# Symmetric squarings, packed windows and an early layer norm outside the loop, with the last two networks' steps interleaved

### What is the reference?

```python
lam = eigvalsh(L)[-1] + 1e-8                       # largest eigenvalue of the 256 x 256 matrix adj
h = relu(LN((2 * L / lam - I) @ x @ Wc + bc)); x1 = h + x
x2 = LN(x1 + attention(x1, mask=adjacency, heads=4) @ Wo + bo)
x  = LN(x + LN(x2 + gelu(x2 @ W1 + b1) @ W2 + b2))          # network 0
h = relu(BN(A_hat @ x @ W1.T + b1))                # BN: statistics over all 32 * 256 rows
x  = LN(x + BN(h @ W2.T + b2))                     # network 1
r = attention(x, bias=alpha * adj) @ Wo + bo + x
x  = LN(x + r + gamma * (adj @ r - r) * is_parent)          # network 2, "the second GNN"
h = relu(adj @ (x @ Wg0 + bg0)); h = relu(adj @ (h @ Wg1 + bg1))
for p in 1, 2, 3, 4:                               # windows of p neighbouring nodes
    h[:, p-1::p] = LSTM_p(windows of p rows of h)  # p steps; the last hidden state replaces the window's last row
x  = LN(x + h)                                     # network 3
```

### Which lines change?

Outside the loop four things are changed. (1) A squaring computes the upper blocks of the symmetric product alone, and gets the lower block from a transpose that sits among the filling matmuls. (2) `aff` and the first chunk of `mm2` begin with a piece of 256 columns, and the batch norms' scale and shift take fewer VectorE operations. (3) For windows of 3 and 4 nodes GpSimd copies the inputs of the later steps into packed tiles (`near`), which TensorE reads. (4) Of the four classes of rows (node index modulo 4) three are final before the fourth pass's last step: they are turned back, added, normalised and stored while the last units run. The result of network 2 goes through DRAM (`kept`), to come back in that order (`Xq`), in place of GpSimd's copy into `X`. Besides, `ORDER_D` interleaves the steps of the four own batches. In the diff, the passing of `between` and `late` down to the filling products is cut, and so are declarations and counts of semaphores.

```diff
@@ -35,10 +35,13 @@
 CH = 512
 NCH = B * N // CH
 OWNCH = OWN * N // CH
+PIECES = [(0, N), (N, CH)] + [(c * CH, (c + 1) * CH) for c in range(1, NCH)]
 STREAMS = 2
 SB = OWN // STREAMS
 SKIP = 4
+LAST = SKIP - 1
 GATES = 4
+CLOSED = [3, 4]
 EPS = 1e-5
...
@@ -103,21 +106,21 @@
 
 ORDER_D = {
     "PE": [("x", 0), ("x", 1), ("x", 2), ("x", 3), ("zt", 0), ("zt", 1), ("zt", 2), ("zt", 3), ("yt", 0), ("yt", 1),
-        ("yt", 2), ("yt", 3), ("qk", 0), ("qk", 1), ("qk", 2), ("qk", 3), ("s", 0), ("s", 1), ("s", 2), ("s", 3),
-        ("v", 0), ("v", 1), ("v", 2), ("v", 3), ("p", 0), ("p", 1), ("p", 2), ("p", 3), ("pv", 0), ("pv", 1),
-        ("pv", 2), ("pv", 3), ("g", 0), ("g", 1), ("g", 2), ("g", 3), ("a0", 0), ("a0", 1), ("a0", 2), ("a0", 3),
-        ("u0", 0), ("u0", 1), ("u0", 2), ("u0", 3), ("u1", 0), ("u1", 1), ("u1", 2), ("u1", 3), ("a1", 0), ("a1", 1),
+        ("qk", 0), ("yt", 2), ("qk", 1), ("yt", 3), ("qk", 2), ("s", 0), ("qk", 3), ("s", 1), ("s", 2), ("v", 0),
+        ("s", 3), ("v", 1), ("v", 2), ("v", 3), ("p", 0), ("p", 1), ("p", 2), ("p", 3), ("pv", 0), ("pv", 1),
+        ("pv", 2), ("pv", 3), ("g", 0), ("g", 1), ("g", 2), ("g", 3), ("a0", 0), ("a0", 1), ("a0", 2), ("u0", 0),
+        ("a0", 3), ("u0", 1), ("u0", 2), ("u0", 3), ("u1", 0), ("u1", 1), ("u1", 2), ("u1", 3), ("a1", 0), ("a1", 1),
         ("a1", 2), ("a1", 3)],
-    "ACT": [("z", 0), ("z", 1), ("z", 2), ("z", 3), ("yt", 0), ("yt", 1), ("yt", 2), ("yt", 3), ("qk", 0), ("qk", 1),
-        ("qk", 2), ("qk", 3), ("s", 0), ("s", 1), ("s", 2), ("s", 3), ("p", 0), ("p", 1), ("p", 2), ("p", 3),
-        ("a0", 0), ("a0", 1), ("a0", 2), ("a0", 3), ("u0", 0), ("u0", 1), ("u0", 2), ("u0", 3), ("sig", 0),
+    "ACT": [("z", 0), ("z", 1), ("z", 2), ("z", 3), ("yt", 0), ("yt", 1), ("qk", 0), ("yt", 2), ("qk", 1), ("yt", 3),
+        ("qk", 2), ("s", 0), ("qk", 3), ("s", 1), ("s", 2), ("s", 3), ("p", 0), ("p", 1), ("p", 2), ("p", 3),
+        ("a0", 0), ("a0", 1), ("a0", 2), ("u0", 0), ("a0", 3), ("u0", 1), ("u0", 2), ("u0", 3), ("sig", 0),
         ("a1", 0), ("a1", 1), ("a1", 2), ("a1", 3)],
-    "DVE": [("zt", 0), ("zt", 1), ("zt", 2), ("zt", 3), ("n5", 0), ("n5", 1), ("n5", 2), ("n5", 3), ("s", 0),
-        ("s", 1), ("s", 2), ("s", 3), ("v", 0), ("v", 1), ("v", 2), ("v", 3), ("wo", 0), ("wo", 1), ("wo", 2),
-        ("wo", 3), ("g", 0), ("g", 1), ("g", 2), ("g", 3), ("n6", 0), ("n6", 1), ("n6", 2), ("n6", 3), ("u0", 0),
+    "DVE": [("zt", 0), ("zt", 1), ("n5", 0), ("zt", 2), ("n5", 1), ("zt", 3), ("n5", 2), ("n5", 3), ("s", 0),
+        ("s", 1), ("s", 2), ("v", 0), ("s", 3), ("v", 1), ("v", 2), ("v", 3), ("wo", 0), ("wo", 1), ("wo", 2),
+        ("wo", 3), ("g", 0), ("g", 1), ("n6", 0), ("g", 2), ("n6", 1), ("g", 3), ("n6", 2), ("n6", 3), ("u0", 0),
         ("u0", 1), ("u0", 2), ("u0", 3), ("u1", 0), ("u1", 1), ("u1", 2), ("u1", 3)],
     "POOL": [("zt", 0), ("zt", 1), ("zt", 2), ("zt", 3), ("yt", 0), ("yt", 1), ("yt", 2), ("yt", 3), ("g", 0),
-        ("g", 1), ("g", 2), ("g", 3), ("n6", 0), ("n6", 1), ("n6", 2), ("n6", 3)]}
+        ("g", 1), ("g", 2), ("g", 3)]}
 UNIT, SECOND, STAGGER = 3, 1.4, 1.5
 
 
...
@@ -153,12 +156,13 @@
         steps[name](b)
 
 
-def by_clock(units, halves):
+def by_clock(units, halves, after=()):
 
     at = []
     for s in range(STREAMS):
         start = STAGGER * s
         at += [(start + UNIT * u + SECOND * half, 1, s, f, (u, s)) for u in range(units) for half, f in halves]
+        at += [(start + UNIT * u + SECOND, 2, s, f, (s,)) for u, f in after]
     for _, _, _, step, which in sorted(at, key=lambda x: x[:3]):
         step(*which)
 
...
@@ -248,13 +252,15 @@
         mv = [sb(f"mv{k}", [P, J, 2]) for k in range(NLN)]
         ve = [sb(f"ve{k}", [P, J]) for k in range(NLN)]
         rs = [sb(f"rs{k}", [P, J]) for k in range(NLN)]
-        bnE, mvE, veE, rsE = ([sb(f"{n}{s}", [P, SB * J] + k) for s in range(STREAMS)] for n, k in
+        bnE, mvE, veE, rsE = ([sb(f"{n}{s}", [P, SKIP] + k) for s in range(STREAMS)] for n, k in
                               [("bnE", [6]), ("mvE", [2]), ("veE", []), ("rsE", [])])
         scratch = sb("scratch", [P, 2 * B + 1])
         bnH = sb("bnH", [P, HC, B // 2, 6])
...
@@ -331,7 +337,10 @@
         tc = [sb(f"tc{s}", [P, CH]) for s in range(2)]
         ht = [sb(f"ht{s}", [P, CH]) for s in range(2)]
         ig = [sb(f"ig{s}", [P, CH]) for s in range(2)]
-        u7 = [sb(f"u7_{s}", [P, SB * J, D]) for s in range(STREAMS)]
+        near = [{(p, st): sb(f"near{s}_{p}{st}", [P, SB * (N // p)]) for p in CLOSED for st in range(1, p)}
+                for s in range(STREAMS)]
+        u7 = [sb(f"u7_{s}", [P, SKIP, D]) for s in range(STREAMS)]
+        Xq = [sb(f"Xq{s}", [P, SKIP, D]) for s in range(STREAMS)]
 
 
         bank = [ctx.enter_context(nc.psum_tensor(f"bank{i}", [P, 512], F32)) for i in range(8)]
...
@@ -473,11 +489,19 @@
 
             bodies("SP", {"ldx": ldx})
 
+            for b in range(OWN):
+                sp.wait_ge(dc["x6"], b + 1)
+                sp.dma_start(kept.rearrange("b (j p) d -> b p j d", p=P)[b], x6[b][:]).then_inc(s_kept[b // SB], 16)
+            by_fours = "(s b) (m q) d -> s (b m) q d"
             for s in range(STREAMS):
-                sp.wait_ge(e_["y"], s + 1)
-                sp.dma_start(out.rearrange("(q b) (j p) d -> q p (b j) d", b=SB, p=P)[s], u7[s][:])\
-                  .then_inc(st_out, 16)
-            sp.wait_ge(st_out, 16 * STREAMS)
+                sp.wait_ge(s_kept[s], 16 * SB)
+                sp.dma_start(Xq[s][:], kept.rearrange(by_fours, b=SB, q=SKIP)[s]).then_inc(s_near[s], 16)
+            for n_, part_ in enumerate([slice(0, LAST), slice(LAST, SKIP)]):
+                for s in range(STREAMS):
+                    sp.wait_ge(e_[s]["y"], n_ + 1)
+                    sp.dma_start(out.rearrange(by_fours, b=SB, q=SKIP)[s][:, part_, :], u7[s][:, part_, :])\
+                      .then_inc(st_out, 16)
+            sp.wait_ge(st_out, 16 * 2 * STREAMS)
 
         @block.gpsimd
         def _(g):
@@ -588,15 +612,19 @@
             def gg(b):
                 rstd(4 + OWN + b, dc["st6"], b, gc["rs6"])
 
-            def n6(b):
-                g.wait_ge(dc["x6"], b + 1)
-                g.tensor_copy(X[:, b, :, :], x6[b][:]).then_inc(gc["save"], 1)
-
-            own_batches("POOL", {"zt": zt, "yt": n5, "g": gg, "n6": n6})
-
-            for s in range(STREAMS):
-                g.wait_ge(e_["st"], s + 1)
-                root(rsE[s][:], mvE[s][:, :, 1], veE[s][:], SB * J).then_inc(e_["rs"], 1)
+            own_batches("POOL", {"zt": zt, "yt": n5, "g": gg})
+
+            for p in CLOSED:
+                for st in range(1, p):
+                    for s in range(STREAMS):
+                        g.wait_ge(L_dve[s]["h"], UNITS.index((p, 0)))
+                        g.tensor_copy(shaped(near[s][p, st], p), windows(s, p, st)).then_inc(L_pool[s], 1)
+
+            for n_, part_ in enumerate([slice(0, LAST), slice(LAST, SKIP)]):
+                for s in range(STREAMS):
+                    g.wait_ge(e_[s]["st"], n_ + 1)
+                    root(rsE[s][:, part_], mvE[s][:, part_, 1], veE[s][:, part_], part_.stop - part_.start)\
+                        .then_inc(e_[s]["rs"], 1)
 
         @block.scalar
...
@@ -617,11 +645,14 @@
             for k in range(SQUARINGS):
                 if k in NORMALISED:
                     a.wait_ge(s_mats, NORM[k])
-                for m in range(J):
-                    a.wait_ge(s_sq, SQUARED[k][m])
-                    scale = inv[:, NORMALISED.index(k) + 1, 1:2] if k in NORMALISED else 1.0
-                    e = a.activation(Pw[(k + 1) % 2][:, m, :], (Sb, Pb)[k % 2][m][:, 0:N], ACT.Copy, scale=scale)
-                e.then_inc(s_sqe, 1)
+                dst, bk = Pw[(k + 1) % 2], (Sb, Pb)[k % 2]
+                scale = inv[:, NORMALISED.index(k) + 1, 1:2] if k in NORMALISED else 1.0
+                a.wait_ge(s_sq, SQUARED[k][0])
+                a.activation(dst[:, 0, :], bk[0][:, 0:N], ACT.Copy, scale=scale).then_inc(s_upper, 1)
+                a.wait_ge(s_sq, SQUARED[k][1])
+                a.activation(dst[:, 1, P:N], bk[1][:, P:N], ACT.Copy, scale=scale)
+                a.wait_ge(s_sq, SQUARED[k][2])
+                a.activation(dst[:, 1, 0:P], bk[0][:, 0:P], ACT.Copy).then_inc(s_sqe, 1)
                 y, u = pre_turn(k)
                 evacuate_pre(y, u)
             a.wait_ge(s_const, 16 * NLOADS)
...
@@ -712,15 +743,15 @@
 
             a.wait_ge(bnorm, SC_H)
 
-            def aff(c, par):
+            def aff(a_, z_):
 
                 for k in range(HC):
-                    x = H[k].rearrange("p (c n) -> p c n", c=NCH)[:, c, :]
+                    x = H[k][:, a_:z_]
                     e = a.activation(x, x, ACT.Relu, bias=shH[:, k, 0:1], scale=scH[:, k, 0:1])
                 e.then_inc(B_["aff"], 1)
 
-            for c in range(NCH):
-                aff(c, c % 2)
+            for a_, z_ in PIECES:
+                aff(a_, z_)
             a.wait_ge(bnorm, SC_O)
```

(171 more changed lines are left out.)

### What did one profiled run look like?

How to read it: one execution, slowest core, us unless ns; L and a number is a source line. 1 busy time by engine, 2 the same in 40 slices (tenths; PEclk the granted TensorE clock), 3 DMA queues, 4 the chain that set the end, 5 groups by cost and what they waited for, 6 DMA issues and landing times.

```text
span 624.9 us, 14072 instructions; the slowest of 8 cores (619.0 to 624.9 us)
## 1 busy us (share of the span) xinstructions
PE 567.3 (91%) x4462; PEld 453.7 (73%) x4462; DVE 408.7 (65%) x1694; ACT 435.5 (70%) x1196; POOL 229.3 (37%) x451
## 2 busy tenths in 40 slices
PE   4999799889999999999999999999974897999993
PEld 3899788667777777877877877877753345976882
DVE  5521534788889889889889889778754344544435
ACT  1433376888988888989989989989841943547552
POOL 1212443274474374364364364454243004020001
PEclk9989999999999999999999999999997798899987
DMA  8930000011011011011011011000000000000001
GB/s 259 323 96 1 2 2 2 3 35 35 2 36 35 3 35 36 2 36 36 2 36 35 2 35 36 2 2 2 1 2 1 0 1 1 1 0 1 1 2 34
DMA packets 14008, 18.28 MB, mean 29 GB/s; under 512 B 880, under 2 KB 10864, under 8 KB 13296
## 3 DMA queue, kind: packets, MB, share of 16 engines
q1 hardware_dynamic: 13936, 17.40, 9.0%
HBM read 16.87 MB, written 0.52 MB: 28 GB/s over the span
## 4 chain that ended last, share of the span: by engine, by line
PE 61%; DVE 6%; issue 3%; POOL 3%; ACT 2%; POOLq 0%; DVEq 0%; ACTq 0%
PE bank L1115 7%; PE bank L932 7%; PE bank L887 6%; PE bank L1022 5%; PE bank L923 4%; PE bank L1006 4%; PE bank L982 4%; PE bank L993 4%; PE bank L952 3%; PE bank L874 3%; PE bank L879 3%; PE bank L964 2%; PE bank L947 2%; PE bank L909 2%; PE bank L910 2%
## 5 line engine op out<-in xcount | busy, mean ns | idle before, releaser
L659 ACT ACTIVATE Ex<-bank,nmax 128x256 f32<-128x256 f32 x256 | 118.9, 477 | 43.3 <-DVE nmax L1317 43.3
L1317 DVE CUSTOM_DVE_ANT_0 bank<-bank,MaskBias 128x256 f32<-128x256 f32 x256 | 100.8, 450 | 19.9 <-PE bank L923 19.8
L515 POOL TENSOR_TENSOR ve<-mv,eps 128x2 f32<-128x2 f32 x104 | 22.3, 214 | 161.9 <-DVE mv L1271 161.5
L516 POOL TENSOR_TENSOR rs<-ve,nhalf 128x2 f32<-128x2 f32 x104 | 72.7, 699 | 8.2
L932 PE MATMUL bank<-ident,Ex 128*128 128x128 f32 x512 | 72.6, 275 | 1.7 <-ACT Ex L659 1.3
L672 ACT ACTIVATE PTs<-bank 128x512 f32<-128x512 f32 x128 | 66.6, 627 | 0.7 <-POOL Hall L503 0.7
L932 PEld LDWEIGHTS bank<-ident,Ex 128*128 128x128 f32 x512 | 58.6, 141 | 6.7 <-ACT Ex L659 5.2
L659 ACT ACTIVATION_READ_ACCUMULATOR Ex<-bank,nmax 128x1 f32 x256 | 53.5, 209 | 0.0
L1268 DVE BATCH_NORM_STATS2 bn<-bank 128x6 f32<-128x128 f32 x144 | 35.4, 288 | 21.5 <-PE bank L964 9.3
L503 POOL TENSOR_TENSOR Hall<-rows,Yt 128x512 f32<-128x512 f32 x16 | 20.9, 1308 | 58.9 <-ACT Yt L609 58.9
L923 PE MATMUL bank<-QK 32*128 32x256 f32 x512 | 36.7, 398 | 5.6 <-ACT PTs L672 5.2
(11 more groups left out here) (241 smaller groups left out, 1399.1 us busy)
## 6 DMA issues: line engine op xcount, KB each, us to landing
Tring<-in_xT SPq DMA_DIRECT2D x16, 256.0 KB, 2.8
Xring<-in_x SPq DMA_DIRECT2D x16, 256.0 KB, 3.3
Hall<-in_xT SPq DMA_DIRECT2D x1, 2048.0 KB, 17.5
weights<-in_weights SPq DMA_DIRECT2D x1, 1152.0 KB, 10.2
Hall<-in_xT SPq DMA_DIRECT2D x1, 1024.0 KB, 11.9
Wih<-in_L_gnn_WihT SPq DMA_DIRECT2D x1, 1024.0 KB, 20.1
Whh<-in_L_gnn_WhhT SPq DMA_DIRECT2D x1, 1024.0 KB, 22.7
Hall<-in_xT SPq DMA_DIRECT2D x1, 768.0 KB, 8.0
```

What stands on the lines that cost most here:

```text
L516: return g.tensor_tensor(out_, tmp, nhalf[:, 0:n_], ALU.pow)
L659: e = a.activation(Ex[h][:, j, :], Hd[h][:, j * N:(j + 1) * N], ACT.Exp, scale=-1.0, bias=nmax[:, h, j:j + 1], accum_out=rsum[par][:, h, j ...
L1317: e = d.tensor_tensor_reduce(o, o, MaskBias[:, j, :], -1.0, LARGEST, ALU.add, ALU.min, nmax[:, h, j:j + 1])
```

### How long did it take before?

| | |
|---|---|
| median of 3 runs | 633.09 us (632.96 to 651.59) |
| profiled execution: its time, and its span | 626.74 us, 624.9 us (slowest core) |
| spans of the 8 cores | 619.0 to 624.9 us |
| busy: TensorE matmul, its weight load | 567.3 us (91%), 453.7 us (73%) |
| busy: VectorE, ScalarE, GpSimd | 408.7 us (65%), 435.5 us (70%), 229.3 us (37%) |
| TensorE busy and granted clock, 20 to 60 us (squarings) | 39.16 of 40 us, 0.93 |
| the same, 486.4 to 516.6 us (`mm2`) | 30.18 of 30.2 us, 0.92 |
| the same, 516.6 to 561 us (networks 2 and 3 up to the LSTM) | 38.57 of 44.4 us, 0.90 |
| the same, 561 to 613 us (LSTM) | 49.47 of 52 us, 0.97 |
| the same, 613 to 625 us (end) | 1.58 of 12 us, 0.69 |

### What happened to the run time?

Faster: a run takes 3.0% less time than it did.

The changed kernel takes 615.89 us (median of 613.89, 615.66, 616.13 and 651.16) against 634.77 us of the kernel before (632.96 to 651.59), on the same chip: 0.9701 of it, with an interval of 0.9644 to 0.9758. Runs such as that of 651.16 us, in which some cores had a far lower mean clock (0.87), are in the medians but not in the ratios. The changed kernel is faster by 3%, and the forecast of 614 us with its range of 608 to 621 held.

A forecast was written before the change was run, and what follows sets the result against it. At the loop's edges TensorE or short chains were taken to bound the kernel, the loop being untouched. Savings of 5, 6, 4, 1.5 and 4 us sum to 20.5, giving 612.6; allowing for waits, 614 us, between 608 and 621.

The forecast's parts named there:

- Squarings: Fifteen squarings at the loop's edges: TensorE sets the pace; 0.38 us less each, 5.7 in all, 5 us taken.
- Last network: Third and fourth LSTM passes: packed copies save 4.8 and 5.5 us; less transposes and layer norm work, 6 us kept.
- The way to a slower kernel that was feared: Last network: pauses in TensorE lower its clock for half of 52 us, giving about 640 us; slower had chance 0.02.
- Own batches: First projection and the product behind the second normalisation can each start some 2 us sooner: 4 us saved.
- Batch norm: Before TensorE starts: half of the 1.53 us for the first 512 columns goes, plus short VectorE operations: 1.5 us.
- End: After the first residual add: of 9.6 us for four row classes about 5.6 stay, so 4 us off.
- the place where too little would come: Last network, forecast at 6 us saved: named as most likely to bring too little.

### Why the time fell by 3%, and where the forecast was off

The main cause is work taken from TensorE where it sets the pace, and work taken from behind the end. Stages are compared on core 4 of both kernels, at full clock apart from short stretches of 0.50. The LSTM's last two passes and the end went there from 45.0 to 34.6 us; with the packed copies taken back they took 40.6 us, with the layer norm put back behind the last step the fourth pass and the end took 24.3 in place of 21.7. The symmetric squarings gave 3.9 us: with whole squarings the stretch took 49.5 us in place of 45.6. The rest is small. The parts do not quite add: the layer norm within the fourth pass is worth 2.6 us beside packed windows, but 4.4 beside strided ones (20.4 and 9.0 us without either part, 20.3 and 4.7 with the layer norm moved alone of the two), where TensorE's step of 2.71 us hides it.

**Squarings: forecast 5 us, measured 3.9.** The forecast took half the columns off two of four products and added a transpose, with TensorE setting the pace. That it sets the pace was right (44.90 of 45.60 us busy). The term was too large because its rows came from a stretch with a granted clock of 0.81, where four products of 256 columns took 2.28 us; at full clock they take 1.89 and start-to-start 1.73. Also, halving the columns of half of them does not save a quarter. The kernel before and, behind it, the changed one, timelines of core 4:

```profile
36.82 1.89 PE L858 MATMUL bank<-Pw 128*128 128x256 f32 x8
38.55 0.28 PE L840 MATMUL bank<-part,ones 128*128 128x1 f32 x2
```

```profile
34.83 1.57 PE L893 MATMUL bank<-Pw 128*128 128x256 f32 x8
36.24 0.28 PE L875 MATMUL bank<-part,ones 128*128 128x1 f32 x2
...
37.81 0.27 PE L905 MATMUL bank<-ident,Pw 128*128 128x128 f32 x1
37.92 0.61 PE L862 MATMUL bank<-Yt,A_T 128*128 128x128 f32 x4
```

From the products to what follows: 1.73 us before, 1.41 after, so 0.32 less, and 0.11 more for the transpose (37.81 to 37.92): 0.21 each, 3.2 for fifteen. Of the rest 0.4 are fewer pauses (49.50 less 48.41 against 45.60 less 44.90); 0.3 is not accounted for.

**Last network: forecast 6 us, measured 6.1 (2.7 and 3.4), out of two errors that cancel.** The forecast had 10.3 us from packed copies, 4.8 of them in the third pass, and took off 4.3 for the transposes and the layer norm between cells. The copies with the layer norm out of the way brought 7.8 (2.7 and 5.1), and what stood against them cost 1.7. The forecast scaled the price of strided reading with the columns: 1.2 us a step in the third pass. The kernel before shows otherwise, timeline of core 4, input and hidden products of the second pass (stride 2) and the third (stride 3):

```profile
568.30 1.98 PE L1115 MATMUL bank<-Hall,Wih 128*128 128x256 f32 x8
570.11 1.89 PE L1115 MATMUL bank<-ht,Whh 128*128 128x256 f32 x8
...
584.72 1.98 PE L1115 MATMUL bank<-Hall,Wih 128*128 128x170 f32 x8
586.53 1.32 PE L1115 MATMUL bank<-ht,Whh 128*128 128x170 f32 x8
```

A step's input products take 1.98 us for 256, for 170 and, in the fourth pass, for 128 columns: at these strides the time does not go by the columns read but by what the view spans, which is 510 or 512 elements in all three. So packing saves 1.98 less 1.32, 0.66 us a step, and four steps make 2.64, which is the third pass's gain. The Trainium skill, page SBUF — State Buffer, section "Door 1: The DMA port swizzle", says that SBUF is read in lines of 16 bytes and that full bandwidth needs at least two accesses in each line; the trace agrees, with no price worth the name at a stride of 8 bytes (1.98 against 1.89) and nearly double time at 16 (1.98 against 1.07). In the fourth pass 5.5 us were forecast for the copies, and 5.1 came when the layer norm stood behind the last step (20.4 to 15.3). The layer norm between the cells then cost 1.7: VectorE's round of statistics, cell, 0.45 us of waiting for the tanh and hidden state took 2.38 us a step, against TensorE's 1.79. That this work would stand against the gain was said; that VectorE's round would set the pass's pace was not. The way to a slower kernel that was feared, pauses in this network that bring the lower clock, did not come: the third pass ran at a granted clock of 1.00 as before, the fourth at 0.97, and at 0.92 before the change.

**Own batches: forecast 4 us; the stretch became 1.5 us shorter, and taking the interleaving back cost 1.8. This is the step that failed.** The forecast was that the first projection of network 2 and the product behind the second normalisation start some 2 us sooner each and that TensorE keeps this. The first projection does start sooner: 8.4 us behind `mm2` (509.9 to 518.3) in place of 10.4 (514.0 to 524.4). But TensorE does not keep it, since its pause at the normalisation is divided and not removed. The changed kernel's core 4 (timeline; L919 turns a normalised batch, L1092 is half of a projection):

```profile
516.71 0.44 PE L919 MATMUL bank<-ident,y 128*128 128x128 f32 x2 [1.22 <-DVE y L1334]
...
518.01 0.44 PE L919 MATMUL bank<-ident,y 128*128 128x128 f32 x2 [0.86 <-DVE y L1334]
...
520.64 1.06 PE L1092 MATMUL bank<-Hall,weights 128*128 128x256 f32 x2
```

The interleaving has two halves, one around the first normalisation and one around the second. The kernel with only the first put back to step by step, core 1:

```profile
518.47 0.44 PE L919 MATMUL bank<-ident,y 128*128 128x128 f32 x2 [2.00 <-DVE y L1334]
```

There TensorE's pauses for `y` are 2.68 us (this one and three of 0.20, 0.20 and 0.28), in the changed kernel 2.08 and a later one of 0.16 for ScalarE, which copies the last projection only after two exponentials. So the first half of the interleaving brought 0.5 us (40.9 to 40.4) where 2 were forecast; TensorE's busy time in the stretch is the same, 36.3 us. The granted clock matters more: on core 4 it is 0.50, the level of 1.2 GHz, from 519.2 to 522.6 us, after these pauses, and a product of the second projection takes 1.06 us in place of 0.60. On core 3 the clock stayed at 1.00; TensorE was busy for 34.9 us in place of 36.3, and the stretch took 39.0. With the first half 18 of 32 traced cores were spared the stretch of 0.50, without it none of 16; what chooses among the cores is open. The other half removed its pause of 1.48 us but for 0.17 and brought 1.3, where 2 were forecast.

**Batch norm: forecast 1.5 us, measured 0.8.** The forecast was that half of the 1.53 us goes in which the norm is applied to the first 512 columns, and some short VectorE operations with it. The way from the loop to `mm2` is 1.1 us shorter, but not by that half: 256 columns take 1.10 us, 0.4 less, and the rest is VectorE's operations. Some 0.2 went behind `mm2` (the first product there 3.4 us behind it in place of 3.7; they are part of the 1.5 of the own batches). But `mm2` itself takes 0.5 us more, since it starts sooner within a stretch of half clock: that stretch ends 5.7 us behind its start (479.3 to 485.0), before the change 4.6 us (483.9 to 488.5), and every microsecond of it is worth half.

**End: forecast 4 us, measured 4.3.** One class of rows, a root and a store are left. With all four classes back behind the last step the end took 9.0 us in place of 4.7.

**The sum.** On core 4 15.9 us went where 20.5 were summed up; the forecast kept 19, and the medians fell by 18.9. That they agree so well is luck in part: their interval alone covers 15 to 23 us, and they are set by cores with the long 0.81 stretch, whose spans went from 628 to 632 us down to 611 to 614. The last network was named as the place where too little would come; it came short in the own batches and the squarings.

### What carries over to other kernels?

Price a stage from rows of its own granted clock and its own access pattern: the strided views here cost by what they span, and rows taken under a lowered clock overstate what is saved. Work moved into a pass that one engine bounds is free only up to that engine's step; where the same change also shortens the step, work out the other engines' step again (here VectorE's 2.38 us against TensorE's 2.71 before and 1.79 after). When the order of a chain is changed so that an engine starts sooner, add up its pauses up to the end of the chain: here one pause of 2.0 us became two of 1.22 and 0.86. And look at the granted clock behind the pause: sparing a core the half clock was worth 1.4 us, the shorter pauses themselves 0.5.

### What did the runs show of the hardware?

Besides 0.50 and 1.00, TensorE's levels of 1.2 and 2.4 GHz, there is a granted clock of 0.81 between them, on some cores and in some runs only. The changed kernel's core 0, in the loop and in the LSTM's passes 1 and 2, 3, 4 (stretch, its length, busy us and instructions of TensorE, its weight load, VectorE, ScalarE and GpSimd, granted clock, DMA):

```profile
110.00:440.00 330.00, 322.04 (x3019) 252.97 (x3017) 273.41 (x1227) 288.74 (x849) 165.95 (x340) 1.00 0.07 21
554.10:575.20 21.10, 19.69 (x63) 13.40 (x61) 7.66 (x16) 13.89 (x30) 0.41 (x1) 0.81 0.01 1
575.20:590.00 14.80, 14.56 (x79) 14.26 (x79) 6.71 (x20) 9.46 (x30) 1.63 (x4) 0.81 0.00 1
590.00:607.30 17.30, 15.24 (x106) 14.79 (x106) 11.75 (x49) 10.13 (x36) 4.68 (x9) 0.81 0.06 23
```

Passes 1 and 2 take 21.1 us in place of the 18.5 of core 4, the third 14.8 in place of 12.9, but the fourth, which waits for VectorE's round, only 17.3 in place of 17.0. In every traced execution with a long stretch of it, it came between 525 and 528 us, and never in the loop, where TensorE is busier; the kernel before had two short ones of 15 us in its trace, at 25 and 537 us. The Trainium skill, page TensorE: Matmul & The Clock Gate, section "Seeing it yourself", tells of a limiter of the peak current that takes a whole die to 13/16 of the clock once three of its cores run dense matmuls, for as long as the load lasts. The level agrees (0.81). The whole die agrees in part: in the traces without the early layer norm and without the first half of the interleaving all four cores of one die had it, but in the trace of the changed kernel cores 0 and 1 had it and cores 2 and 3 of the same die did not, and in two others it was a pair as well. The load does not agree in the traces, as it spared the densest 330 us on all eight cores. But it can cover them too: in an untraced run of 681.66 us, of the kernel with the layer norm put back, cores 4 to 7 had a mean clock of 0.81 over the whole execution. What sets it off stays open; no run here varied it.
